# Loads on two queues, a PSUM bank for turned rows, and a second norm on GpSimd in an eight-core transformer block

### Which function is being tuned?

```python
mod = (silu(c) @ wmod).reshape(8, 6, 1, 1024)
sa, ca, ga, sb, cb, gb = (mod[:, i] for i in range(6))
ga = (2 * (ga >= 0) - 1) * maximum(abs(ga), 0.25)      # gb likewise
h = layernorm(x) * (1 + ca) + sa
q, k, v = h @ W_q.T, h @ W_k.T, h @ W_v.T              # 16 heads of 64
attn = einsum('bthd,bshd->bhts', q, k) * decay / 8
y = einsum('bhts,bshd->bthd', attn, v)
y = group_norm(y over t and the 64 of a head) * gn_weight + gn_bias
x = x + ga * (y @ W_o.T)
h = layernorm(x) * (1 + cb) + sb
s = h @ Win + bin_                                     # 1024 -> 64
g = einsum('btmh,mh->btm', relu(s[..., None] * W1 + b1), W2) + b2
x = x + gb * (g @ Wout + bout)
```

### What does the change do?

Four things. (1) Chunks 2 and 3 of x are issued from ScalarE's queue, chunks 0 and 1 stay on SyncE's; on GpSimd's queue chunks 4 to 7 go ahead of some wq pieces, and wq lies in DRAM as eight whole pieces; TensorE runs mod(0) and mod(1) earlier among the first turns. (2) Chunks 8 to 15 are turned into psY and not psM, so psm_free no longer waits for their copies; their norm stands two blocks earlier and their turn one block earlier. (3) ffn_in stands one step later (even tt from 4 on), ffn_mid and ffn_out too, and the lists of the last chunks are changed to match. (4) GpSimd applies the second norm of chunks 0 to 13 by a tensor_scalar, ScalarE keeps 14 and 15; GpSimd's late x loads stand between these passes.

```diff
@@ -67,11 +67,11 @@
 MIX_AT = {POS["v", c - c % 4, 0] + 2 * (c % 4) + 2: c for c in range(NCH)}
 
 NORM_AT = {3 + i: 4 + i for i in range(4)}
-NORM_AT.update({POS["k", 4 * (g - 2), 0] + 1 + 2 * i: 4 * g + i for g in (2, 3) for i in range(4)})
+NORM_AT.update({POS["k", 4 * (g - 2), 0] - 1 + 2 * i: 4 * g + i for g in (2, 3) for i in range(4)})
 SCALE_AT = {n + 1: c for n, c in NORM_AT.items()}
 
 HTURN_AT = {5: (4,), 6: (5,), 7: (6, 7)}
-HTURN_AT.update({POS["k", 4 * (g - 2), 0] + 3 + 2 * i: (4 * g + i,) for g in (2, 3) for i in range(4)})
+HTURN_AT.update({POS["k", 4 * (g - 2), 0] + 2 + 2 * i: (4 * g + i,) for g in (2, 3) for i in range(4)})
 KTURN_AT = {POS["k", c, 1] + 1: c for c in range(NCH)}
 
 AFFINE_AT = {7: (1, 0, 8)}
@@
+POOL_T = tuple(range(14))
@@ -92,7 +94,7 @@
         return nc.dram_tensor(name, shape, F32, kind="ExternalInput").ap()
 
     x_d = din("x", [T, D])
-    wq_d = din("wq", [128, 8192])
+    wq_d = din("wq", [8, 128, 1024])
     wk_d = din("wk", [128, 8192])
     wv_d = din("wv", [128, 8192])
     wo_d = din("wo", [128, 8192])
@@ -193,14 +195,12 @@
 
 
     def ps_t(c):
-        if c >= 8:
-            return psM[:].bitcast(BF16)
-        ps = ps_b if c % 4 < 2 else psY
+        ps = ps_b if c < 8 and c % 4 < 2 else psY
         return ps[:].bitcast(BF16)[:, 1024 * (c % 2):1024 * (c % 2 + 1)]
 
 
     def ps_o(t):
-        return ps_a[:] if t >= 10 and t % 2 == 0 else psY[:]
+        return ps_a[:] if t >= 9 and t % 2 == 1 else psY[:]
 
 
     def ps_s(t):
@@ -448,17 +448,19 @@
                 done(v.tensor_add(xr(t), ps[:], xr(t)), ("x2", t))
                 settle()
                 ln_stats(16 + t, xr(t))
-                if t >= 6:
-                    out_add(t - 6)
+                if t >= 7:
+                    out_add(t - 7)
                 ln_scale(16 + t)
                 if t in (1, 3):
                     gn_apply(2 + t // 2)
-            for t in range(10, NCH):
+            for t in range(9, NCH):
                 out_add(t)
 
         @blk.scalar
         def _(sc):
             sc.dma_start(kb_sb[:], kb_d[:, :]).then_inc(S["s_kb"], 16)
+            for c in (2, 3):
+                sc.dma_start(xa[c][:], x_d[128 * c:128 * (c + 1), :]).then_inc(S[f"s_x{c}"], 16)
             sc.dma_start(kf_sb[:], kf_d[:, :]).then_inc(S["s_kf"], 16)
             sc.wait_ge(S["s_small"], 16)
             sc.activation(silf[:], sm_sb[:, I_C:I_C + 8], AF.Silu).then_inc(S["a_sil"], 1)
@@ -536,8 +538,6 @@
                 sc.wait_ge(S["d_seq"], vm[("rho", 16 + t)])
                 if t >= 2:
                     sc.wait_ge(S[f"s_h2{(t - 2) % 8}"], 16 * ((t - 2) // 8 + 1))
-                else:
-                    sc.wait_ge(S["t_hT"], 15 + t)
                 sc.activation(hn[t % 2][:], xr(t), AF.Identity, bias=nmr[:, 16 + t:17 + t],
                               scale=rho[:, 16 + t:17 + t]).then_inc(S["a_hn"], 1)
 
@@ -587,18 +587,19 @@
                               scale=1.0).then_inc(S["a_g"], 1)
 
             for t in range(NCH - 1):
-                if t >= 4 and t % 2 == 0:
-                    relu(t // 2 - 2, 0, 8)
                 if t >= 5 and t % 2 == 1:
-                    ffn_g((t - 5) // 2)
+                    relu((t - 5) // 2, 0, 8)
+                if t >= 6 and t % 2 == 0:
+                    ffn_g((t - 6) // 2)
                 ln_sd(16 + t)
-                ln2_apply(t)
-            ffn_g(5)
-            relu(6, 0, 4)
+                if t not in POOL_T:
+                    ln2_apply(t)
+            relu(5, 0, 8)
             ln_sd(31)
             turned_2(14)
+            ffn_g(5)
             ln2_apply(15)
-            relu(6, 4, 8)
+            relu(6, 0, 8)
             turned_2(15)
             relu_1(14)
             ffn_g(6)
@@ -614,12 +615,11 @@
             for k in range(4):
                 wm_load(k)
             for j in range(8):
-                g.dma_start(wq[:, 1024 * j:1024 * (j + 1)],
-                            wq_d[:, 1024 * j:1024 * (j + 1)]).then_inc(S[f"s_wq{j}"], 16)
-                if j >= 4:
-                    g.wait_ge(S["a_hn"], j - 3)
-                    g.dma_start(xa[j - 4][:], x_d[128 * j:128 * (j + 1), :]).then_inc(
-                        S[f"s_xq{j - 4}"], 16)
+                g.dma_start(wq[:, 1024 * j:1024 * (j + 1)], wq_d[j, :, :]).then_inc(S[f"s_wq{j}"], 16)
+                for c in {3: (4, 5), 4: (6,), 5: (7,)}.get(j, ()):
+                    g.wait_ge(S["a_hn"], c - 3)
+                    g.dma_start(xa[c - 4][:], x_d[128 * c:128 * (c + 1), :]).then_inc(
+                        S[f"s_xq{c - 4}"], 16)
             for h in range(2):
                 o = 4096 * h
                 g.dma_start(wk[:, o:o + 4096], wk_d[:, o:o + 4096]).then_inc(S[f"s_wk{h}"], 16)
@@ -635,16 +635,28 @@
                 wm_load(k)
             g.wait_ge(S["t_blk"], 64)
             g.dma_start(wo[:], wo_d[:, :]).then_inc(S["s_wo"], 16)
+            def xr_load(t):
+                g.dma_start(xr(t), x_d[128 * t:128 * (t + 1), :]).then_inc(S[f"s_xr{t % 12}"], 16)
+
+            for t in range(4):
+                g.wait_ge(S["a_hn"], 13 + t)
+                xr_load(t)
+            g.wait_ge(S["t_blk"], 88)
+            for t in range(4, 8):
+                xr_load(t)
+            g.wait_ge(S["t_blk"], 96)
+            for t in range(8, 12):
+                xr_load(t)
             for t in range(NCH):
-                if t < 4:
-                    g.wait_ge(S["a_hn"], 13 + t)
-                elif t == 4:
-                    g.wait_ge(S["t_blk"], 88)
-                elif t == 8:
-                    g.wait_ge(S["t_blk"], 96)
-                elif t >= 12:
-                    g.wait_ge(S[f"s_o{t - 12}"], 16)
-                g.dma_start(xr(t), x_d[128 * t:128 * (t + 1), :]).then_inc(S[f"s_xr{t % 12}"], 16)
+                if t in POOL_T:
+                    g.wait_ge(S["d_seq"], vm[("rho", 16 + t)])
+                    if t >= 2:
+                        g.wait_ge(S[f"s_h2{(t - 2) % 8}"], 16 * ((t - 2) // 8 + 1))
+                    g.tensor_scalar(hn[t % 2][:], xr(t), rho[:, 16 + t:17 + t], nmr[:, 16 + t:17 + t],
+                                    ALU.mult, ALU.add).then_inc(S["p_hn"], 1)
+                if 8 <= t < 12:
+                    g.wait_ge(S[f"s_o{t - 8}"], 16)
+                    xr_load(t + 4)
 
         @blk.sync
         def _(s):
@@ -656,26 +668,29 @@
                 s.dma_start(xa[c % 4][:], x_d[128 * c:128 * (c + 1), :]).then_inc(
                     S[f"s_x{c % 4}"], 16)
 
-            for c in range(4):
-                x_load(c)
+            x_load(0)
+            x_load(1)
             s.dma_start(iota_sb, io_d[:, :]).then_inc(S["s_io"], 16)
             for c in range(8, NCH):
                 x_load(c)
-            for t in range(NCH + 6):
+            for t in range(NCH + 7):
                 if t < NCH - 2:
                     p = t // 2
                     if t == 0:
                         s.wait_ge(S["t_blk"], NBLK)
                     if p >= 6:
                         s.wait_ge(S["t_s"], p - 5)
-                    s.wait_ge(S["a_hn"], 16 + t + 1)
+                    if t in POOL_T:
+                        s.wait_ge(S["p_hn"], t + 1)
+                    else:
+                        s.wait_ge(S["a_hn"], 16 + t + 1 - len(POOL_T))
                     s.dma_start_transpose(
                         h2T(p).rearrange("p (d t) -> p d t", d=8)[:, :, 128 * (t % 2):128 * (t % 2 + 1)],
                         hn[t % 2][:]).then_inc(S[f"s_h2{t % 8}"], 16)
-                if t >= 6:
-                    s.wait_ge(S["d_seq"], vm[("out", t - 6)])
-                    s.dma_start(out_d[128 * (t - 6):128 * (t - 5), :], xr(t - 6)).then_inc(
-                        S[f"s_o{(t - 6) % 12}"], 16)
+                if t >= 7:
+                    s.wait_ge(S["d_seq"], vm[("out", t - 7)])
+                    s.dma_start(out_d[128 * (t - 7):128 * (t - 6), :], xr(t - 7)).then_inc(
+                        S[f"s_o{(t - 7) % 12}"], 16)
             for b in range(12):
                 s.wait_ge(S[f"s_o{b}"], 32 if b < 4 else 16)
 
@@ -699,9 +714,8 @@
                                       start=(ic == 0), stop=(ic == 7))
                 mm.then_inc(S["t_mod"], 1)
 
-            def psm_free(hs, ks, mods):
-
-                t.wait_ge(S["a_hT"], hs)
+            def psm_free(ks, mods):
+
                 if ks:
                     t.wait_ge(S["a_kT"], ks)
                 if mods > 4:
@@ -711,6 +725,9 @@
                 t.wait_ge(S["a_hn"], c + 1)
                 if 4 <= c < 8:
                     t.wait_ge(S["a_hT"], c - 3)
+                elif c >= 8:
+                    t.wait_ge(S["a_hT"], c - 1)
+                    t.wait_ge(S["a_y"], 4 * (c // 4 - 2))
                 for dc in range(8):
                     mm = t.transpose(ps_t(c)[:, 128 * dc:128 * (dc + 1)],
                                      hn[c % 2][:, 128 * dc:128 * (dc + 1)], ident)
@@ -784,6 +801,7 @@
                 g, i = divmod(c, 4)
```

(53 more changed lines are left out.)

### What did one profiled run look like?

One profiled execution on the slowest core, in us unless ns is written; L12 is line 12 of the kernel. 1 busy time (PEld: TensorE's weight loads), 2 busy tenths in 40 slices (PEclk: granted clock), 3 DMA queues, 4 the chain that ended last, 5 costly groups with the idle time before them and its releaser, 6 DMA issues.

```text
span 429.8 us, 7700 instructions; the slowest of 8 cores (421.9 to 429.8 us)
## 1 busy us (share of the span) xinstructions
PE 335.4 (78%) x2778; PEld 171.4 (40%) x2778; DVE 243.5 (57%) x504; ACT 167.3 (39%) x256; POOL 27.0 (6%) x52
## 2 busy tenths in 40 slices
PE   0014956987699996689988999999468789897963
PEld 0013422443355543345433555555323344443441
DVE  1114573464467575435585444694778877575634
ACT  2127364035443105454100244334302576463791
POOL 4015200000000000000002000010100000000000
PEclk9999996999899999999998999999969999897965
DMA  8999999999256550016209600050402225788325
GB/s 164 204 193 176 230 209 204 210 167 188 79 114 120 96 103 1 2 15 133 52 0 192 201 3 2 2 189 10 167 30 48 50 50 132 204 163 213 123 114 229
DMA packets 28085, 51.39 MB, mean 120 GB/s; under 512 B 18255, under 2 KB 18511, under 8 KB 25872
## 3 DMA queue, kind: packets, MB, share of 16 engines
q0 software_dynamic: 8656, 31.86, 37.2%
q1 hardware_dynamic: 19104, 18.64, 15.5%
q10 hardware_dynamic: 288, 0.40, 0.5%
HBM read 60.20 MB, written 8.39 MB: 160 GB/s over the span
## 4 chain that ended last, share of the span: by engine, by line
PE 53%; DVE 15%; DMA 11%; ACT 10%; issue 8%; DVEq 1%; SPq 0%; ACTq 0%
PE ps_a L754 22%; PE ps_a L745 11%; DMA xa<-x 7%; DMA hT<-hn 4%; ACT hn L475 3%; DVE lst L250 3%; PE ps_b L773 3%; PE ps_a L873 2%; DVE lst L251 2%; PE psY L801 2%; PE psY L792 2%; PE psM L722 2%; PE psM L697 2%; ACT qf L552 1%; ACT hn L541 1%
## 5 line engine op out<-in xcount | busy, mean ns | idle before, releaser
L355 DVE TENSOR_TENSOR st<-ps_b,kb_sb 128x512 bf16<-128x512 f32 x64 | 41.2, 686 | 42.4 <-PE ps_b L773 42.3
L745 PE MATMUL ps_a<-hT,wq_sb 128*128 128x512 bf16 x256 | 61.6, 397 | 3.5 <-DVE hT L275 2.8
L754 PE MATMUL ps_a<-wk_sb,hT 128*128 128x512 bf16 x256 | 60.4, 387 | 2.3 <-DVE t1c L381 2.3
L754 PE MATMUL ps_a<-wv_sb,hT 128*128 128x512 bf16 x256 | 61.6, 384 | 0.0
L468 ACT ACTIVATE sd<-mv,epst 128x1 f32<-128x1 f32 x32 | 9.5, 296 | 100.0 <-DVE mv L253 77.3
L344 DVE TENSOR_TENSOR kt<-ps_a,kf_sb 128x512 bf16<-128x512 f32 x32 | 22.1, 690 | 32.5 <-PE ps_a L754 32.4
L745 PEld LDWEIGHTS ps_a<-hT,wq_sb 128*128 128x128 bf16 x256 | 25.1, 100 | 35.5 <-issue 9.8
L335 DVE SCALAR_TENSOR_TENSOR qf<-ps_a,kf_sb,tabq 128x512 bf16<-128x512 f32 x32 | 23.9, 748 | 25.8 <-PE ps_a L745 24.1
L754 PEld LDWEIGHTS ps_a<-wk_sb,hT 128*128 128x128 bf16 x256 | 24.6, 99 | 30.1 <-issue 5.0
L515 ACT CAST vt<-ps_a 128x512 bf16<-128x512 f32 x32 | 18.7, 584 | 42.2 <-PE ps_a L754 42.2
L490 ACT COPY kfm<-psM 128x1024 bf16<-128x1024 bf16 x16 | 16.2, 1010 | 46.5 <-PE psM L722 46.5
(11 more groups left out here) (124 smaller groups left out, 409.6 us busy)
## 6 DMA issues: line engine op xcount, KB each, us to landing
ybf<-wm POOLq DMA_DIRECT2D x12, 1024.0 KB, 12.1
xa<-x SPq DMA_DIRECT2D x12, 512.0 KB, 14.6
xa<-x POOLq DMA_DIRECT2D x12, 512.0 KB, 16.6
out<-xa SPq DMA_DIRECT2D x8, 512.0 KB, 4.6
wq_sb<-wq POOLq DMA_DIRECT2D x8, 256.0 KB, 37.5
wk_sb<-wk POOLq DMA_DIRECT2D x2, 1024.0 KB, 29.6
wv_sb<-wv POOLq DMA_DIRECT2D x2, 1024.0 KB, 43.8
wq_sb<-wo POOLq DMA_DIRECT2D x1, 2048.0 KB, 13.6
```

The costliest lines, as they stand in the source:

```text
L355: done(v.tensor_mul(st[c % 2][:, 1024 * gg + 512 * rnd:1024 * gg + 512 * (rnd + 1)], ps_b[:, 512 * gg:512 * (gg + 1)], mask), ("S", c, rnd))
L745: mm = t.matmul(ps, wq[:, 1024 * h + 128 * dc:1024 * h + 128 * (dc + 1)], hT[c % 3][:, 512 * dc:512 * (dc + 1)], start=(dc == 0), stop=(dc ...
L754: mm = t.matmul(ps, hT[c // 4 % 3][:, 512 * dc + 128 * i:512 * dc + 128 * (i + 1)], w[:, 4096 * h + 512 * dc:4096 * h + 512 * (dc + 1)], s ...
```

### What were the times without the change?

| what | value |
|---|---|
| time, median of 3 runs | 432.44 us (429.3 to 432.58) |
| profiled execution, its own time | 431.51 us |
| its span on the slowest core (core 2) | 429.8 us |
| spans of the eight cores | 421.9 to 429.8 us |
| TensorE matmul busy | 335.4 us, 78% |
| VectorE (DVE) busy | 243.5 us, 57% |
| ScalarE (ACT) busy | 167.3 us, 39% |
| GpSimd (POOL) busy | 27.0 us, 6% |
| chain that ended last | PE 53%, DVE 15%, DMA 11%, ACT 10% |
| 0 to 48 us: PE busy, DMA share | 12.4 us, 97% |
| 395 to 430 us: PE busy, granted clock | 24.3 us, 0.70 |

### What was predicted before the run?

Loads were taken to bound the start, TensorE waiting at its turns the middle, and ffn_in's waits with a ScalarE-set tail the FFN stage: 432.4 - 6 - 9 - 3 = 414.4, say 415 us, range 405 to 425.

### Did it help?

New time over old: 0.950, so faster.

The changed kernel took 409.83 and 410.38 us, against 432.04 us before (median of 4 runs): ratio 0.950, 95% interval 0.943 to 0.958. Two more of its runs, in which one die's granted clock was 0.82 instead of 0.94, are left out. The profiled execution took 410.38 us, its slowest core (core 3) 408.8 us; before, 431.51 us and 429.8 us.

The account below looks back on a forecast made before the run.

Parts of the forecast that it names:

- 6 us at the start: Loads before the first projection: two queues give x a larger share, first projection at about 36 instead of 42.99 us.
- 9 us in the middle: TensorE's turns: own bank removes 6.3 us of copy waits, earlier norm most of 6.7 us; 9 us gained after some returns.
- 3 us in the FFN stage: FFN stage: one step more distance removes most of ffn_in's 8.2 us wait, less a longer tail; net 3 us gained.
- some comes back as evacuation waits: Middle: part of the 6.7 and 6.3 us removed at TensorE's turns returns as evacuation waits, leaving 9 us gained.
- The two waits: Middle, TensorE's turns: 6.7 us for normed rows and 6.3 us for copies out of the shared psM.
- 34 us: Start: with chunk 3 of x landing near 24 us, the wmod slices on the same DMA engines end near 34 us.
- the forecast's 3 to 5 us: Tail behind the last projection: one ReLU group and one more output product move there, costing 3 to 5 us.
- The way to slower: FFN stage: GpSimd's pass over 8 us against 6.9 us a step, giving about 439 us; chance of slower 0.06.

### Why was the prediction right in the time and wrong in its terms?

The forecast was 415 us, from three gains: 6 us at the start, 9 us in the middle, 3 us in the FFN stage. Measured were 410 us; on the median core the start gave 0.1 us, the middle 21.8, and the FFN stage with its tail lost 3.2. So the time came out near because errors cancelled: some 6 us too much at the start, 6 too much in the FFN stage, 13 too little in the middle. That much is luck; only the place of the main gain was right.

**The cause of the gain.** The kernel got faster because rows of x are turned into a bank that nothing else uses at that time and are normed two blocks ahead of where they were. The kernel before with only that (psY for the turns of chunks 8 to 15, their earlier norm and turn, and one moved wait) took 408.2 us against 432.3 us; the whole change takes 410.1 us, with its loads undone 410.3 us. TensorE was busy 103 of 119 us in the two stretches where this acts and is busy 101.8 of 102 us now.

**The middle: right mechanism, half the size.** The forecast took 6.7 us of waits for normed rows and 6.3 us for copies out of the shared bank, and discounted them to 9 us since "some comes back as evacuation waits". Nothing came back: TensorE's waits there fell to 0.2 us. And the two rows were not all: 2.0 us under VectorE's rho and 0.8 us under kt stood at the same turns of k, and with either half of the repair alone both are gone. The four rows make 15.8 us, the two stretches gave 19.1. Part of the difference is clock: on the slowest core the granted clock was 0.94 from 92 to 121 us, by estimate 0.06 of 29 us or 1.7 us of work, and is 1.00 now; the rest, under 2 us, stays open. The remaining 2.6 us of the middle are a line of the diff that the forecast did not price: the wait for the folded bias stood behind block 63 and now stands behind block 66, where the bank is next written. The page before shows it as 2.3 us of idle time of the k projections under t1c:

```profile
L754 PE MATMUL ps_a<-wk_sb,hT 128*128 128x512 bf16 x256 | 60.4, 387 | 2.3 <-DVE t1c L381 2.3
```

Block 64 ended 5.5 us after block 63 before, 1.9 us now; behind this wait too the clock was down, at 0.83 from 225 to 235 us.

**What the terms could not show.** The two waits were counted as two gains that add. They do not: with the bank alone the kernel took 425.4 us and the wait for normed rows rose from 6.7 to 11.5 us; with the earlier norm alone it took 425.9 us and the turns waited 13.7 us for the copy of k, 8 times 1.7 us. Each alone gains 3 to 4 us in this stretch, the two together some 19. Each repair uncovers the other cause, because the turn needs its rows and its bank at the same place in one engine's list.

**The start: the step that failed.** The forecast said that the wmod slices would end near 34 us once x was out of the way, and the first projection start near 36 us. On the median core the last of the first four chunks of x did land at 20.5 instead of 32.9 us, but the fourth slice at 39.9 instead of 39.4 us, and the product from it must precede the first projection. It was as late before, but hidden: its product stood in TensorE's list behind the turn of chunk 3, so no row showed TensorE waiting for it. The forecast has no row for its 34 us; the trace before holds the landing. A slice at 34 us would not have given the 6 us either: the first piece of wq, which the first projection reads too, is issued behind the slices and landed at 41.8 us before and 41.3 us after on the median core. A second queue shared a full set of DMA engines out differently (DMA share 0.96 in the first 45 us after, 0.97 in the first 48 us before) and moved the end of these loads by half a microsecond. The Trainium skill, in "DMA: Bandwidth & Descriptors", section "Issuing engines are not separate DMA queues", states that transfers started by different engines "will ultimately run on the same 16 DMA engines and interleave with each other"; the trace agrees, by the two pairs of landings above. With the loads put back as they were the changed kernel took 410.3 us.

**The FFN stage: the waits went, the gain did not come.** ffn_in's wait for transposed rows fell from 8.2 to 0.6 us on the slowest cores, as forecast. But on the median core the loop went only from 78.0 to 75.3 us. The 8.2 us were read on the core that lost most: the seven other cores before had 2.6 to 6.3 us. And once it no longer waits, TensorE nearly sets the pace: it is busy 32.9 of 35 us between 345 and 380 us. The tail costs more than the forecast's 3 to 5 us: on the median core it went from 24.3 to 29.8 us. With the old loads and ScalarE's norm the new order alone took it from 23.9 to 28.4 us: one ReLU group of 3.7 us more stands behind the last projection on ScalarE. GpSimd's norm in the new order took it on to 29.8 us. In the chain of waits of the changed kernel with the old loads, just ahead of the tail, two transposes follow each other (start, length, what):

```profile
361.52 1.19 POOL hn L654
362.78 8.45 DMA hT<-hn
...
372.86 5.28 DMA hT<-hn
```

GpSimd must wait for the first before it may write its buffer again, and ScalarE's pass for chunk 14 waits for the second. The median of the 14 transposes is 3.1 us; these ran beside output stores and x loads.

**The way to slower** that was named, a pass of 8 us or more on GpSimd, did not occur: it takes 1.19 to 1.24 us in the mean and 1.38 us at most. The 6.9 us a step that it was held against also counted the tail in; on the median core before a step took 5.2 us (78.0 us for 15). The Trainium skill's "GPSIMD Engine Reference", section "Engine selection", calls GpSimd "roughly line-rate" with one input; the trace agrees in so far as ScalarE takes 1.24 us for the same tile; no row has VectorE on it.

Not settled: where the kernel before and the one with the bank, the earlier norm and the moved wait alone were measured together, the slowest core lies 3 to 7 us above the median core in the first and 2 to 5 us in the second, so a few of the 24 us between them are spread that shrank, for a reason that no run isolates.

### What carries over to other kernels?

When an in-order engine waits at one place for two things, its rows show whichever came last, and taking one away shows the other; repair both before judging either, and count the stretch's idle time (here 15.9 of 119 us), not the row; and read the clock behind the wait, which was down here at two places and made the repair worth more than the idle time. A transfer that lands early is worth nothing while another of the same full DMA engines must land first: list every transfer that the first product needs and find the last one, even if no row waits for it. Distance in a software pipeline is paid at the end of the loop, as work behind the last step; where the loop is already at TensorE's pace, it may cost more than it gives.

### What did the hardware show that was not expected?

Moving a pass to an idle engine held another one up. VectorE's group-norm passes (128x512, bf16) come in groups of eight that take 2.67 us; the two groups that run beside a GpSimd norm take 3.39 us. The eight are not all slower: read one by one, seven take about 0.4 us, one of them wholly inside GpSimd's pass, and the third takes 1.13 us and ends 0.15 us behind GpSimd's. That is so on all eight cores of the three kernels that norm on GpSimd. GpSimd's pass takes 1.38 and 1.31 us at these two places and 1.18 to 1.20 us at the others, where VectorE's residuals and statistics beside it keep their usual time. In the kernel after:

```profile
309.85 3.39 DVE L435 TENSOR_SCALAR ybf<-ybf,ga,gb 128x512 bf16<-128x512 bf16 x8
310.11 1.38 POOL L655 TENSOR_SCALAR hn<-xa,rho,nmr 128x1024 bf16<-128x1024 f32 x1 [2.65 <-DVE nmr L259]
313.16 1.21 DVE L448 TENSOR_TENSOR xa<-ps_a,xa 128x1024 f32<-128x1024 f32 x1
...
314.63 5.30 PE L888 MATMUL ps_a<-wq_sb,ybf 128*128 128x512 bf16 x16 [2.16 <-DVE xa L448]
```

The residual of chunk 2 stands behind these passes and starts 0.7 us later for it, and a projection of TensorE waits 2.16 us for that residual. The "GPSIMD Engine Reference" of the Trainium skill, section "Key points", says that GpSimd shares its SBUF interfaces with VectorE and contends with instructions in a two-port mode or with two SBUF inputs. That VectorE is held up beside GpSimd agrees with that; which of VectorE's modes these passes ran in, and why one pass and not the others was held, no row shows.
